# A value tile of the second layer moved from the experts' stage into the second attention, and the first silu ahead of seven pieces

### Which function is being tuned?

```python
x = x + xattn0(layernorm(x), ctx)          # w_q, w_k, w_v, w_o, no biases
x = x + ffn0(layernorm(x))                 # 8 experts of width 1024, the best 2 of sigmoid gates
x = x + xattn1(layernorm(x), ctx, ctx)     # with biases
x = x + ffn1(layernorm(x))                 # 8 experts of width 128, gelu, the best 1

def ffn0(x):
    gate_scores = sigmoid(x @ gate_w.T + balance_bias)
    topk_scores, topk_idx = top_k(gate_scores, 2)      # normalised, scattered into comb
    h = silu(einsum('td,ehd->teh', x, w1))
    return einsum('te,ted->td', comb, einsum('teh,edh->ted', h, w2))
```

### Which lines change?

One value tile fewer stands among the expert steps (two in place of three). The two tiles between experts and attention are now tiles 2 and 3, and tiles 4 and 5 are in the attention's first and second step. Seven of the ten pieces ahead of the first silu go behind it: on ScalarE behind the spread gates' copies, on VectorE behind the gating of the first hidden rows. In the last stage the mask is transposed after the first pair's hidden product and spread ahead of the third's, and VectorE's low part of the last piece goes behind the third pair's gating. The work is the same in sum.

```diff
--- before.py
+++ after.py
@@ -180,7 +180,7 @@
                 for p, (name, e) in enumerate(FFN_STEPS) if name == "w1"}
 REST_PIECES = {p: STEP_PIECES[p][PIECES * (p == EARLY_STEP) + len(GATED_PIECES.get(p, ())):] for p in range(NSTEPS - 1)}
 
-TAIL_AT = (2, 2, 1, 1, 1, 3, 10)
+TAIL_AT = (2, 2, 1, 1, 1, 3, 3, 7)
 
 ATT0_AT = (0, 0, 2, 2, 1, 1, 1, 1, 1, 1, 1, 1, 0, 0, 0, 0, 0, 0)
 assert sum(STEP_PIECES, []) == pieces_of(AFTER_TAIL, NS - 5)
@@ -350,7 +350,7 @@
 
         RAW_AT = {7: (0,), 8: (1,), 9: (2, 3)}
 
-        V1_AT = {8: [0], 10: [1], 12: [2]}
+        V1_AT = {10: [0], 12: [1]}
 
         def values_at(layer, s):
 
@@ -786,8 +786,8 @@
                         output_product(layer, 0)
                     if layer == 0 and s < KT_TILES - EARLY_V0:
                         vals(0, EARLY_V0 + s)
-                    if layer == 1 and s == 1:
-                        vals(1, KT_TILES - 1)
+                    if layer == 1 and s < 2:
+                        vals(1, KT_TILES - 2 + s)
                     if s == HALF_OUT_AT:
                         output_transpose(layer, 0)
                     if layer == 0 and s in FIRST_PART:
@@ -1005,13 +1005,14 @@
                     gate_spread()
                 for t in V1_AT.get(p, ()):
                     vals(1, t)
+            pe.wait_ge(v_lo[1], 2)
+            keep_warm(3, J_BANK)
+            outputs_back()
+            vals(1, KT_TILES - 4)
+            norm_transpose(2)
             keep_warm(3, J_BANK + 1)
-            outputs_back()
+            queries(1)
             vals(1, KT_TILES - 3)
-            norm_transpose(2)
-            keep_warm(3, J_BANK)
-            queries(1)
-            vals(1, KT_TILES - 2)
             stack_queries(1)
             attend(1)
             bias_columns(6, 7)
@@ -1023,12 +1024,12 @@
             bias_columns(28, 32)
             gate(1)
             hidden_last(0)
+            mask_transpose()
             hidden_last(1)
-            mask_transpose()
-            hidden_last(2)
             pe.wait_ge(mask_out, 1)
             mask_spread(0)
             mask_spread(1)
+            hidden_last(2)
             hidden_last(3)
             output_bias()
             for e in range(NE):
@@ -1138,8 +1139,8 @@
                 for s in range(NH + 2):
                     if layer == 0 and 1 <= s <= KT_TILES - EARLY_V0:
                         vals_high(0, EARLY_V0 + s - 1)
-                    if layer == 1 and s == 2:
-                        vals_high(1, KT_TILES - 1)
+                    if layer == 1 and s in (1, 2):
+                        vals_high(1, KT_TILES - 3 + s)
                     if layer == 0 and s in SECOND_PART:
                         keys_high(1, SECOND_PART[s])
                     if s >= 2:
@@ -1247,6 +1248,7 @@
                     silu(e)
                 if p == 0:
                     gates_out()
+                    split(tail_pieces(7))
                 if name == "w1":
                     split(GATED_PIECES[p])
                     if e > 0:
@@ -1258,11 +1260,11 @@
                     split(REST_PIECES[p])
                 for t in V1_AT.get(p, ()):
                     vals_high(1, t)
-            vals_high(1, KT_TILES - 3)
+            vals_high(1, KT_TILES - 4)
             norm_high(2)
             queries_high(1)
             stacked_out(1)
-            vals_high(1, KT_TILES - 2)
+            vals_high(1, KT_TILES - 3)
             attend(1)
             split(pieces_of(NS - 3, NS - 3)[:2])
             load_table(ACT.Gelu)
@@ -1402,8 +1404,8 @@
                         row_max(layer, s)
                     if layer == 0 and 1 <= s <= KT_TILES - EARLY_V0:
                         vals_low(0, EARLY_V0 + s - 1)
-                    if layer == 1 and s == 2:
-                        vals_low(1, KT_TILES - 1)
+                    if layer == 1 and s in (1, 2):
+                        vals_low(1, KT_TILES - 3 + s)
                     if layer == 0 and s in SECOND_PART:
                         keys_low(1, SECOND_PART[s])
                     if s >= 2:
@@ -1589,6 +1591,8 @@
                     split(STEP_PIECES[p][:PIECES])
                 if name == "w1":
                     hidden_gate(e)
+                    if p == 0:
+                        split(tail_pieces(7))
                     split(GATED_PIECES[p])
                     if e > 0:
                         hidden_low(e)
@@ -1599,12 +1603,12 @@
             outputs_add()
             norm(2, X_FFN0)
             norm_low(2)
-            vals_low(1, KT_TILES - 3)
+            vals_low(1, KT_TILES - 4)
             queries_low(1)
             dve.wait_ge(ln_out[2], 1)
             v.tensor_tensor(x[0:TQ, :], x[0:TQ, :], boB[0:TQ, :], ALU.add).then_inc(x_upd, 1)
             stacked_out(1)
-            vals_low(1, KT_TILES - 2)
+            vals_low(1, KT_TILES - 3)
             attend(1)
             split(pieces_of(NS - 3, NS - 3)[:1])
             sum_heads(1, 1)
@@ -1621,11 +1625,13 @@
             inner_biases()
             dve.wait_ge(param_hi, 1)
             low(b2h[0:NE, 1, :], by_expert[0:NE, :], W_SCALE, b2h[0:NE, 0, :]).then_inc(param_lo, 1)
-            split(pieces_of(NS - 1, NS - 1)[1:])
+            split(pieces_of(NS - 1, NS - 1)[1:3])
             hidden_pre(0)
             for pair in range(1, NE // 2):
                 hidden_pre(pair)
                 hidden_last_low(pair - 1)
+                if pair == 2:
+                    split(pieces_of(NS - 1, NS - 1)[3:])
             hidden_last_low(NE // 2 - 1)
             dve.wait_ge(y1_ps, 1)
             dve.wait_ge(x_upd, X_ATT1)
```

### What does the profiler show before the change?

The page is one execution under the profiler, slowest core; times in us unless marked ns, Lnnn a source line. Parts: engine busy times, 40 slices in busy tenths (PEclk is TensorE's granted clock), DMA queues, the critical chain, the costliest instruction groups (busy, mean ns, idle before and its releaser), DMA issues.

```text
span 255.7 us, 6908 instructions; the slowest of 8 cores (251.9 to 255.7 us)
## 1 busy us (share of the span) xinstructions
PE 229.0 (90%) x2874; PEld 179.1 (70%) x2874; DVE 198.6 (78%) x374; ACT 180.4 (71%) x368; POOL 67.9 (27%) x84
## 2 busy tenths in 40 slices
PE   6789999899889899799986999999988898789984
PEld 2356545577666589799886887979845486678962
DVE  3558735897896887999889799897654799988671
ACT  2479628979885587986977888795833689889150
POOL 1010695067710000000000000000059999910100
PEclk9999999999999999999997999999999979999999
DMA  6995589999999406999999999999994400000001
GB/s 132 303 326 185 139 219 246 213 415 308 317 300 201 143 37 199 299 311 315 315 338 320 338 296 310 314 340 317 249 260 118 168 3 3 0 3 1 3 0 32
DMA packets 10173, 53.28 MB, mean 208 GB/s; under 512 B 1640, under 2 KB 1768, under 8 KB 4638
## 3 DMA queue, kind: packets, MB, share of 16 engines
q1 hardware_dynamic: 10142, 52.84, 68.6%
HBM read 48.20 MB, written 0.20 MB: 189 GB/s over the span
## 4 chain that ended last, share of the span: by engine, by line
PE 62%; DVE 19%; ACT 9%; DMA 4%; issue 4%; SPq 1%; POOL 0%; POOLq 0%; ACTq 0%; DVEq 0%
PE psum L621 43%; DVE shared L1288 5%; DMA shared<-in_ctx 4%; DVE negmax L1375 4%; PE psum L753 3%; PE psum L885 3%; PE psum L926 3%; DVE W L1288 2%; DVE KT L1288 2%; PE psum L832 2%; PE psum L767 2%; PE psum L741 2%; ACT shared L1123 2%; ACT W L1063 2%; ACT shared L1133 2%
## 5 line engine op out<-in xcount | busy, mean ns | idle before, releaser
L1063 ACT ACTIVATE W<-stage 128x512 f16<-128x512 f32 x108 | 60.1, 623 | 7.7 <-DMA stage<-in_w 5.4
L1288 DVE SCALAR_TENSOR_TENSOR W<-stage,W 128x512 f16<-128x512 f32 x96 | 60.1, 687 | 6.7 <-ACT W L1063 6.7
L587 POOL TENSOR_TENSOR rstd<-ve,mhalf 100x1 f32<-100x1 f32 x4 | 2.8, 709 | 139.0 <-DVE ve L1323 126.6
L621 PE MATMUL psum<-ctxH,W 128*128 128x361 f16 x192 | 34.4, 327 | 2.6 <-DVE ctxH L1545 2.6
L621 PE MATMUL psum<-xT,W 128*128 128x100 f16 x672 | 32.1, 207 | 2.5 <-issue 2.1
L1375 DVE TENSOR_REDUCE negmax<-psum 100x1 f32<-100x722 f32 x32 | 28.8, 903 | 6.8 <-PE psum L741 6.8
L621 PEld LDWEIGHTS psum<-xT,W 128*128 128x128 f16 x672 | 31.0, 97 | 3.4 <-issue 2.3
L621 PE MATMUL psum<-W,ctxH 128*128 128x512 f16 x144 | 32.9, 379 | 0.0
L1123 ACT ACTIVATE shared<-psum,negmax 100x722 f32<-100x722 f32 x32 | 27.8, 869 | 4.9 <-DVE negmax L1375 4.7
L753 PE MATMUL psum<-small,shared 100*128 100x100 f32 x192 | 24.1, 263 | 7.7 <-DVE shared L1288 6.4
L753 PEld LDWEIGHTS psum<-small,shared 100*128 100x128 f32 x192 | 19.6, 144 | 14.9 <-issue 12.0
(11 more groups left out here) (143 smaller groups left out, 342.3 us busy)
## 6 DMA issues: line engine op xcount, KB each, us to landing
stage<-in_w SPq DMA_DIRECT2D x32, 1024.0 KB, 8.9
Kst<-KT SPq DMA_DIRECT2D x48, 90.2 KB, 6.7
W<-in_w SPq DMA_DIRECT2D x3, 1024.0 KB, 13.0
stage<-in_wq SPq DMA_DIRECT2D x2, 1024.0 KB, 10.8
stage<-in_wv SPq DMA_DIRECT2D x2, 1024.0 KB, 10.0
stage<-in_wo SPq DMA_DIRECT2D x2, 1024.0 KB, 12.6
shared<-in_ctx SPq DMA_DIRECT2D x4, 361.0 KB, 8.3
stage<-in_wk SPq DMA_DIRECT2D x4, 256.0 KB, 6.9
```

The lines of the kernel that those rows point to most:

```text
L621: ins = mm(out, lhs[i][k == 2], rhs[i][k == 1], start=first and i == 0 and k == 0, stop=last and i == n - 1 and k == 2)
L1063: nc.scalar.activation(out[:, 0, :], src, copy, scale=W_SCALE)\
L1288: return v.scalar_tensor_tensor(out, src, scale, high, ALU.mult, ALU.subtract)
```

### How fast was the old version?

| | |
|---|---|
| median of 3 runs | 257.98 us |
| profiled execution | 258.38 us, span of its slowest core 255.7 us |
| spans of the cores | 251.9 to 255.7 us |
| TensorE busy | 229.0 us (90%) |
| VectorE busy | 198.6 us (78%) |
| ScalarE busy | 180.4 us (71%) |
| GpSimd busy | 67.9 us (27%) |
| HBM read | 48.20 MB |

### Did it help?

Run time went up by 0.62%.

The kernel after takes 259.36 us (median of 39 runs), the kernel before beside it 257.67 us: a ratio of 1.0062, 95% interval 1.0045 to 1.0078, or 1.6 us slower. The ratio and its interval leave out the executions in which the cores of a die ran some per cent longer at a lower clock. The profiled execution took 259.46 us; the spans of its cores are 253.2 to 256.7 us.

A forecast was written before the change was run, and what follows sets the result against it. TensorE was taken to set the experts' stage, transfers close behind, and VectorE the second attention. Gains of 1.3 + 0 + 0.8 = 2.1 us, less 0.4 us for supply, gave 256.3 us, range 254.6 to 258.2 us.

The forecast's parts named there:

- The first silu ahead of seven of the ten pieces of weights: Experts' stage, before the first raw product: TensorE's 1.33 us wait for gated hidden rows goes, taking 1.3 us off.
- The tile in the attention: Second attention, ahead of the first transposition of probabilities: the moved value tile costs about 2.7 us, VectorE having little slack.
- The tile among the experts: Experts' stage: leaving the value tile out of TensorE's own chain gives 2.75 us; with its attention cost, the move gives nothing.
- The allowance for supply: Experts' stage: transfers at 0.98 can't follow an earlier TensorE and later loads start later; 0.4 us of the gain goes.
- The end: Before the last stage's first gated hidden rows: one piece put behind and the mask's work brought ahead give 0.8 us.
- The strongest other way: Experts' stage: last units arrive too late, the 2.75 us become a wait, attention cost stays: 258.6 us; no separate chance given.

### Why was the prediction wrong?

It forecast 256.3 us, a gain; the kernel became 1.6 us slower (ratio 1.0062, 1.0045 to 1.0078). The main cause is that the value tile's time is paid in full in the second attention and not given back among the experts. With the first silu's move alone the experts' outputs were copied out at 182.20 us; with the tile taken out as well, on the same chip, at 182.18 us, while the stretch behind grew from 50.51 to 53.17 us. TensorE's lead among the experts turned into two kinds of waits, for its own instructions and for the low fp16 parts of the hidden rows ("low hidden rows" below), which VectorE makes.

**The first silu ahead of seven of the ten pieces of weights, 1.3 us off: right.** In the profile the raw product of the first expert starts 1.42 us earlier (mean), and with this part alone the kernel was 1.4 us faster on one chip (ratio 0.9944) and 0.9 us on another (0.9966). It has a price that the forecast named and hardly counted: the seven pieces convert later, so the next loads start later (from 105 to 115 us the mean rate fell from 313 to 291 GB/s). ScalarE's waits for loads among the experts were 8.7 us before (mean over the cores); with this part alone they were 9.2 us on one chip and 10.4 us on another, with the tile's move alone 8.4 us on the first of these. So they grow by this part and not by the tile's.

**The tile in the attention costs 2.7 us: right.** The stretch from the experts' outputs to the attention's output grew by 2.2 us from profile to profile, and by 2.7 us on one chip.

**The tile among the experts gives 2.75 us, since it stands in TensorE's own chain: this step failed.** The profile showed TensorE busy 74.40 of 80.00 us, and it was read as the limit. It runs there with little slack behind two suppliers. The first is its own instructions: they come in packets of 16384 bytes every 127 or 128 matmuls, over DMA engines that are busy at a share of 0.98, and a packet starts 3.8 us (before) or 4.3 us (after; medians) behind the start of the block of matmuls that runs at the time. A block of short matmuls takes only 5.6 us, and TensorE then stops until the next packet is in. A value tile's thirteen matmuls take 2.96 us for few instructions, and so it covers the delivery: between matmuls 1480 and 1607 the block with the tile took 7.9 us without a stop, and without the tile 7.0 us in place of 5.6. The second is the hidden rows: TensorE waited 1.96 us (mean) for their low parts, nothing before. Their silu, gating and split stand in ScalarE's and VectorE's order among the pieces of weights, and ScalarE's waits for loads grew from 8.7 to 10.7 us (means over the cores). Ahead of the last expert's gating VectorE still waited 1.61 us for TensorE's product and its silu in the kernel before; with the first silu's move alone it waited 0.06 us, and with the tile moved too 0.00 us (one chip). VectorE, which has its own pieces to convert, then sets when the last low hidden rows are ready (177.64 and 177.45 us), and the chain that ended last runs through a load of 8.99 us and VectorE's work there, where before it ran through TensorE alone. This fits that some of a tile's time came back while the silu stood where it stood (1.3 us at the outputs for 2.96 us moved; 2.1 us for 2.75 us of the first tile's matmuls left out of the kernel before), and none with it moved. With the experts' products in a third fewer instructions (their sums then fall on one another) the first kind of stop was 0.0 us on all cores, and the second grew to 6.5 us; with 2.1 MB less to load the second fell from 2.07 to 0.81 us, the first stayed (4.53 and 4.50 us), and the kernel was level with before (ratio 1.0001).

**The allowance for supply, 0.4 us: the mis-sized term.** It measured about 3.6 us in the profile: 1.2 us more of stops without a semaphore, 1.96 us of waits for hidden rows, and some 0.4 us by TensorE's clock, which was at its lower level for 1.28 us per core in this stretch in place of 0.43 us. Of the 4.4 us of lead (1.42 + 2.96) about 0.8 us aren't accounted for by waits over 0.25 us. The forecast set the transfers against TensorE, and not what stands between the conversions in ScalarE's and VectorE's order, nor TensorE's own instructions.

By the Trainium skill's "Runtime: NRT & Kernel Launch", section "Instruction fetch mechanics", instructions are refilled in blocks of 16 KiB, 256 instructions. The trace agrees: packets of 16384 bytes, 127 matmuls with their weight loads apart. The same section of the Trainium skill calls the cost of crossing such a boundary "mostly hidden". Here it isn't: 3.85 us per core before the change and 5.07 us after.

**The end, 0.8 us off: right, a little large.** With the mask's work and one of VectorE's pieces moved, the time from the attention's output to the last addition went from 16.90 us to 16.33 us: 0.6 us.

**The strongest other way came by its sum, and not by its mechanism.** The prediction said that the last units of weights might arrive too late for the earlier TensorE, so that the tile's time turns into a wait while its cost in the attention stays, with 258.6 us. The tile's time did turn into waits, but none of TensorE's waits of over 0.25 us was for a unit: they were for instructions and low hidden rows. The measured 259.36 us is beyond even that sum, since the earlier start of 1.42 us was gone by the experts' outputs too.

What stays open: how much the tile's move alone costs. On its own it gave back 1.0 to 1.3 of 2.96 us among the experts (against a profile of before that was taken apart from it) and took a ratio of 1.0049 (1.0000 to 1.0098); 1.3 us of what it lost were stops for instructions, none were waits for hidden rows. It isn't shown either why the instruction packets come as late as they do: with 2.1 MB less to load the stops nearly went in the kernel before and stayed in the kernel after. And whether another place for the seven pieces would keep the silu's gain and the loads both wasn't tried.

### What carries over to other kernels?

An engine that is busy 93% of a stage need not be what sets the stage's length: before work is moved out of it, look for the stops that no semaphore explains and for what its next inputs stand behind in the other engines' order. Two changes that each let TensorE run ahead of the same suppliers need not add: here one gained 0.9 to 1.4 us alone, and the other added nothing on top of it in the stage. Look whether the supplier still waits for the engine that is made faster; once it doesn't (VectorE's wait fell from 1.61 to 0.06 us), a further lead is lost. Long matmuls between many short ones can be cheap, because they give the instructions time to come in: the block of 127 matmuls with the tile took 7.9 us and without it 7.0 us. Moved to the attention, the tile cost its whole length.

### What did the runs show of the hardware that was not expected?

- TensorE's instructions come over the same DMA engines as the weights, and it can stop for them. With the DMA engines at a share of 0.98 to 1.00, a packet of 16384 bytes starts 3.8 us (median, kernel before) behind the start of the block before it, and a matmul that was stopped for it starts 1.0 to 1.6 us behind its end. With 2.1 MB less to load in the kernel before, the packets start 2.56 us behind it, and the stops fall from 3.85 to 0.81 us per core (profiled apart). In the kernel after the same lighter loads left both as they were on one chip (4.2 us; 4.53 and 4.50 us).
- One matmul of 200 columns in place of two of 100 with the same weights took the stops away altogether (5.07 to 0.0 us per core). The mean record of one went from 207 to 249 ns in the hidden products. The kernel was still no faster than the kernel before (ratio 1.0033): TensorE then waited 6.5 us for low hidden rows.
- A wait of 2.80 us in the last step was followed by the lower clock level for 3.41 us: 96 matmuls took 6.02 us and not 4.42 us. So a wait can cost a second time. It didn't each time: of the two traces of the kernel after, waits of 2.57 and 2.62 us in the same step were followed by the full clock.
